# Graph attention and a two-part graph layer on one core: the attention matrix turned by a transposing DMA, weight splits spread out, and an own order for the last two units

## The chip, the core and the metric

One Trainium2 chip, one core of it. The metric is the device time of one launch, in microseconds (us). The median of several runs counts; every time below is in us.

## What is computed

128 graphs of 64 nodes, 384 features (D), 12 heads. Two residual blocks follow each other, each behind a layer norm with a ReLU:

```python
h = jnp.maximum(_layernorm(x, axis=-1), 0.0)
x = x + _L0_gnn_ref(h, adj, Wq, bq, Wk, bk, Wv, bv, beta)     # masked multi-head attention on the graph
h = jnp.maximum(_layernorm(x, axis=-1), 0.0)
x = x + _L1_gnn_ref(h, adj, Wl, bl, Ws, bs, Wr, br, ln_w, ln_b)   # two rounds of the layer below
def layer(h, params):
    u = jnp.einsum('bid,bjd->bij', h, h) / temper
    a = jax.nn.softmax(u, axis=-1)
    delta = a * adjacency_matrix
    attn = delta / (jnp.sum(delta, axis=-1, keepdims=True) + 1e-10)
    hl, hs, hr = h @ wl.T + b_l, h @ ws.T + b_s, h @ wr.T + b_r
    diag_a = jnp.diagonal(attn, axis1=1, axis2=2)
    ctx = (jnp.einsum('bij,bjd->bid', attn * upper, hl) + diag_a[..., None] * hs
           + jnp.einsum('bij,bjd->bid', attn * lower, hr))
    ...                       # layer norm of ctx, scale, shift, ReLU
```

## The kernel before, in words

**Units and stages.** The 128 graphs go through in 32 units of 4 graphs, 256 rows, two tiles of 128 rows (t = 0, 1), two graphs (gr) to a tile. Every product is made of three fp16 matmuls, of the high and low halves of its operands; each value is therefore split, as a rule by a cast on ACT (the high half) and a subtraction on POOL or DVE (the low half). The program is a software pipeline. Iteration i does the first block (project, scores, attend) of unit i, the first round of the second block (stage E) of unit i-1, the second round (stage F) of unit i-2, and the output of unit i-3. Iterations 4 to 29 are a loop on the chip; the first four real ones and the last five are written out. Iteration 32, in which no attention block is left, has an order of its own, called `seam`.

**Order.** There is no scheduler. Each engine has a `body(i)`, a list of calls in the order in which the engine issues them, and semaphores (a name and a count for each unit) tie the engines together. TensorE's results go to eight PSUM banks; the table FILLS fixes which group of matmuls fills which bank in which turn. In one iteration TensorE runs: three QK projections (L444), V (L454), transposes TF (L436), DE0 and DE1, scores S (L535), similarity U (L469), DE2, DF0 to DF5, DE3, the flip (L501), attend O (L557), DE4, DE5, CF, CE. DE and DF are the products with the stacked weights of stage E and F: k = 0, 1 the two graphs of tile 0 (L482), 2 the self term of tile 0 (L454), 3 to 5 the same for tile 1. CF and CE (L516) are the two context products, attn times hl or hr; all of them need both halves of the split `d_full`, which holds the product plus bias: DVE adds the bias (`weigh_full`, L1145), ACT casts the high half (`weigh_hi`, L700), POOL subtracts the low half (`weigh_lo`, L929).

**The attention of a graph layer** is made for both stages at once, four tiles of 128 by 128 (E of unit i-1, F of unit i-2). DVE takes the maximum (L1090), ACT the exponential, POOL multiplies by the adjacency (m_s, L914) and by the upper, lower and diagonal masks (ea, L920); DVE sums (`attention_sums`: easum L1098, den L1101, rden L1104). Then ACT scales (`attention_scale`, attn in fp32, L726), TensorE turns the four tiles with fp32 transposes into bank 7 (`flip_attention`, L501), ACT casts the high half of the turned matrix (`attention_hi`, aT, L738), and DVE subtracts the low half (`attention_lo`, L1118, one instruction with one operand in PSUM). DVE also makes the diagonal (`attention_diagonal`: diag_sum L1110, diag L1112), and the mask of the next unit's scores (`mask`: madd, L1190 and L1193).

**DVE's order around this** is DF0 to DF3, `attention_sums`, DF4, DF5 (the last into c_F), `attention_diagonal`, `mask`, DE3, `attention_lo`, the two halves of o (L1270), DE4. **POOL's** is ea, the low halves of DF0 and DF1, four small operations of a layer norm (`inverse_root`: L894, L897, L900, L905), the low halves of DF3 and DF4, that of DE3, the two additions x1 (L1026), that of DE4. **SP**, whose queue issues the transfers, sends the two transposes pT (L406), then adj, then a store of x_res (L422).

**At the start**, the nine weights 128 by 384 by 3 are split: high halves on ACT, low halves on DVE (`split_weights`, L1069); weights 6 to 8 in iteration 1, in one block of nine DVE instructions ahead of `attention_sums`. **At the end**, iteration 32 runs E of unit 31 and F of unit 30, iteration 33 runs F of unit 31 alone, in the order of `body`.

Of the kernel before, what the change touches and what calls it, by code (L numbers as in the profile page):

```python
# [30 lines left out]
P = 128  # L31
N = 64
# [25 lines left out]
def wround(r, which):  # L58
# [12 lines left out]
    + [("DE", 3), ("A", 0), ("O", 0), ("O", 1), ("DE", 4), ("DE", 5), ("CF", 0), ("CF", 1), ("CE", 0), ("CE", 1)]  # L71
)

FILLS_SEAM = (
    [("TF", 0), ("TF", 1), ("U", 0), ("DE", 0), ("DE", 1), ("DE", 2), ("DE", 3), ("DE", 4), ("A", 0), ("DE", 5)]
    + [("CE", 0), ("CE", 1)] + [("DF", k) for k in range(6)] + [("CF", 0), ("CF", 1)]
# [3 lines left out]
    "DF": (1, 4, 5, 2, 3, 6), "A": (7,), "O": (1, 4), "CF": (3, 6), "CE": (4, 7),  # L80
}
PER = {}
for _fill in FILLS:
# [4 lines left out]
       "U": 1, "A": 1}  # L88
# [12 lines left out]
    "attn": 1, "a_hi": 1, "exp0": 2, "p_hi": 2,  # L101
# [15 lines left out]
def build(nc, x, adj, weights, cols, rows, biases, beta, out):  # L117
    U = x.shape[0] // UG
    ctx = ExitStack()
    with ctx:  # L120
# [66 lines left out]
        attn = sb("attn", [P, 2 * T, 2, N])  # L187
        aT = sb("aT", [P, 2, 2 * T, P], F16)
# [56 lines left out]
        def fills_of(i):  # L245
            return FILLS_SEAM if is_last(i - 1) else FILLS
# [11 lines left out]
        def wait_bank(pe, i, g, k):  # L258

            at = fills_of(i).index((g, k))  # L260
            mine = BANK_OF[g, k]
            earlier_fills = [(f, 0) for f in reversed(fills_of(i)[:at])]
            for back in (1, 2, 3):
                earlier_fills += [(f, back) for f in reversed(fills_of(i - back))]
            for (pg, pk), back in earlier_fills:
                u = i - back - LAG[pg]
                if BANK_OF[pg, pk] == mine and (joint_live(u) if pg in "UA" else live(u)):
                    name, k_read = last_read(pg, pk)
                    pe.wait_ge(sem[name], due(name, u, k_read))
                    return  # L270

        def last_read(g, k):
# [4 lines left out]
                "U": ("u_exp", 1), "A": ("a_lo", 1),  # L277
# [11 lines left out]
        def iterations(eng, body, seam=None):  # L289
# [4 lines left out]
            for i in SPECIAL_LAST:  # L294
                (seam if seam is not None and is_last(i - 1) else body)(i)

# [5 lines left out]
        def _(sp):  # L302
# [29 lines left out]
            def turn_first_layer(uE):  # L332
                if live(uE - 1):
# [6 lines left out]
                  .then_inc(sem["hE_turned"], 16)  # L340

# [13 lines left out]
            def body(i):  # L355
# [42 lines left out]
                if live(i):  # L398
# [3 lines left out]
                    for t in range(T):  # L402
# [5 lines left out]
                          .then_inc(sem["p_turned"], 16)  # L408
                if is_first(i):
# [19 lines left out]
        def _(pe):  # L429
# [29 lines left out]
            def similarity(stage_, slot):  # L459


                h_ = hT[stage_]
# [24 lines left out]
            def weigh_sides(i, g, stage_, r, t, graphs):  # L487
                for gr in graphs:
                    wait_bank(pe, i, g, 3 * t + gr)
                    pe.nop(nofuse=True)  # L490
                    stack(ps(g, 3 * t + gr), r, hT[stage_], t, gr).then_inc(filled[g], 1)

            def weigh_self(i, g, stage_, r, t):
                wait_bank(pe, i, g, 3 * t + 2)
                dense(ps(g, 3 * t + 2)[:, 0:D], wround(r, 1), hT[stage_], t).then_inc(filled[g], 1)

            def flip_attention(i, v):
                wait_bank(pe, i, "A", 0)
# [836 lines left out]
```

## Time and profile before

| | |
|---|---|
| median of 3 runs | 1250.06 (1249.7 to 1250.41) |
| the profiled execution | 1253.45 |
| its span, first to last instruction or transfer | 1251.8 |
| TensorE (PE) busy | 1164.8, 93% of the span |
| POOL busy | 1028.0, 82% |
| DVE busy | 922.9, 74% |
| ACT busy | 732.6, 59% |
| PE's share of the chain that ended last | 90% |

The span is one execution; 1.65 us of its own time lie outside it, and it is 3.4 us above the median. "Busy" counts an instruction from start to end, and neighbouring instructions overlap a little, so a start to start distance is shorter than a duration. "PEclk" in a table by stretches is the granted TensorE clock, 1.00 for 2.4 GHz and 0.50 for 1.2 GHz. "Idle before" in brackets is the engine's idle time ahead of the row and, behind the arrow, what ended it.

### The profile page before, as it was taken

The numbers are of one execution on the slowest core, as the hardware profiler recorded it, in microseconds if no ns is written. First come the engines' busy times: TensorE is split into PE (matmuls) and PEld (weight loads), VectorE is DVE, ScalarE is ACT, GpSimd is POOL, SyncE is SP. The second block draws the span as 40 slices with busy tenths as digits, with TensorE's granted clock in tenths as the row PEclk, the third lists the DMA queues.
The fourth block names the chain that finished last, engine by engine and source line by source line (L and its number), as shares of the span: only waits on it lengthen the run. The fifth ranks groups of instructions, "written<-read, shape, count | busy, mean of one in ns | idle before, by whom it ended". The sixth has DMA issues, their size and how long they took to land.

```text
span 1251.8 us, 45451 instructions
## 1 busy us (share of the span) xinstructions
PE 1164.8 (93%) x16832; PEld 817.1 (65%) x16832; DVE 922.9 (74%) x2052; ACT 732.6 (59%) x1662; POOL 1028.0 (82%) x1271
## 2 busy tenths in 40 slices
PE   3559999999999999999999999999999999999674
PEld 2447677676677776766777767667777676667442
DVE  4766788777777877777778777777787777767544
ACT  3546665656666666566666665666666656655431
POOL 3768888898988888989888889998888899887642
PEclk9779999999999999999999999999999999999796
DMA  7856756555666555556665555666665555664211
GB/s 203 194 117 122 141 132 129 107 127 122 138 140 144 125 123 115 122 124 135 143 143 127 121 110 126 126 135 143 141 129 119 110 128 127 135 133 95 56 16 26
DMA packets 385404, 154.93 MB, mean 124 GB/s; under 512 B 340304, under 2 KB 377040, under 8 KB 385360
## 3 DMA queue, kind: packets, MB, share of 16 engines
q1 hardware_dynamic: 376656, 141.74, 52.2%
q0 software_dynamic: 8704, 12.58, 6.0%
q8 instruction: 29, 0.48, 0.2%
q14 instruction: 15, 0.12, 0.0%
HBM read 40.25 MB, written 25.17 MB: 52 GB/s over the span
## 4 chain that ended last, share of the span: by engine, by line
PE 90%; DVE 2%; POOL 2%; DMA 2%; issue 1%; ACT 1%; SPq 1%; POOLq 0%; DVEq 0%; ACTq 0%
PE bank L482 31%; PE bank L454 23%; PE bank L444 15%; PE bank L535 5%; PE bank L516 5%; PE bank L557 4%; PE bank L469 3%; PE bank L436 2%; PE bank L501 2%; DVE w_lo L1069 1%; DMA qx_both<-q_both 1%; DMA hT_A<-h_nat 0%; SPq L351 0%; DMA pT<-p_nat 0%; POOL p_nat L982 0%
## 5 line engine op out<-in xcount | busy, mean ns | idle before, releaser
L1145 DVE TENSOR_TENSOR d_full<-bank,bias_rows 128x384 f32<-128x384 f32 x256 | 142.4, 556 | 131.2 <-PE bank L482 130.6
L482 PE MATMUL bank<-w_hi,hT_E 128*64 128x384 f16 x1536 | 208.6, 333 | 4.8 <-issue 3.3
L482 PE MATMUL bank<-w_hi,hT_F 128*64 128x384 f16 x1536 | 202.4, 332 | 0.0
L444 PE MATMUL bank<-hT_A,w_hi 128*128 128x256 f16 x1152 | 192.8, 275 | 0.0
L444 PE MATMUL bank<-hT_A,w_lo 128*128 128x256 f16 x576 | 158.7, 275 | 18.3 <-DMA hT_A<-h_nat 18.3
L929 POOL TENSOR_TENSOR d_half_E<-d_full,d_half_E 128x384 f16<-128x384 f32 x128 | 124.4, 1048 | 18.7 <-ACT d_half_E L700 15.5
L482 PE MATMUL bank<-w_lo,hT_F 128*64 128x384 f16 x768 | 128.8, 330 | 0.6 <-issue 0.6
L482 PE MATMUL bank<-w_lo,hT_E 128*64 128x384 f16 x768 | 129.2, 331 | 0.0
L482 PEld LDWEIGHTS bank<-w_hi,hT_F 128*64 128x64 f16 x1536 | 88.5, 111 | 55.0 <-issue 19.7
L482 PEld LDWEIGHTS bank<-w_hi,hT_E 128*64 128x64 f16 x1536 | 89.4, 111 | 53.4 <-issue 20.1
L444 PEld LDWEIGHTS bank<-hT_A,w_hi 128*128 128x128 f16 x1152 | 113.4, 98 | 13.9
L929 POOL TENSOR_TENSOR d_half_F<-d_full,d_half_F 128x384 f16<-128x384 f32 x128 | 115.1, 929 | 7.6 <-ACT d_half_F L700 7.6
L745 ACT ACTIVATE p_nat<-s 128x768 f16<-128x768 f32 x64 | 53.5, 836 | 111.9 <-POOL s L974 111.9
L982 POOL TENSOR_TENSOR p_nat<-s,p_nat 128x768 f16<-128x768 f32 x64 | 104.7, 1656 | 13.9 <-ACT s L747 13.7
L454 PE MATMUL bank<-w_hi,hT_E 128*128 128x384 f16 x384 | 106.1, 332 | 2.5 <-issue 2.5
L454 PE MATMUL bank<-w_hi,hT_F 128*128 128x384 f16 x384 | 104.8, 328 | 0.0
L974 POOL TENSOR_TENSOR s<-s,s_max 128x768 f32<-128x768 f32 x64 | 101.2, 1627 | 4.2 <-DVE s_max L1170 4.1
L700 ACT CAST d_half_E<-d_full 128x384 f16<-128x384 f32 x128 | 64.1, 536 | 65.1 <-DVE d_full L1145 65.1
L454 PE MATMUL bank<-w_hi,hT_A 128*128 128x384 f16 x384 | 98.9, 326 | 0.0
L726 ACT ACTIVATE attn<-ea,rden 128x128 f32<-128x128 f32 x128 | 41.0, 390 | 89.5 <-POOL ea L920 72.0
L967 POOL TENSOR_TENSOR x_res<-x_res,param_rows 128x768 f32<-128x768 f32 x32 | 58.5, 1829 | 29.9 <-DVE y L1205 29.5
L946 POOL TENSOR_TENSOR z_nat<-z,z_nat 128x384 f16<-128x384 f32 x64 | 58.5, 914 | 30.0 <-ACT z L690 30.0
(131 smaller groups left out, 3218.8 us busy)
## 6 DMA issues: line engine op xcount, KB each, us to landing
v_dup<-v_both SPq DMA_DIRECT2D x128, 198.0 KB, 5.7
x_ln<-x SPq DMA_DIRECT2D x32, 384.0 KB, 3.9
x_res<-x SPq DMA_DIRECT2D x32, 384.0 KB, 3.6
qx_both<-q_both SPq DMA_DIRECT2D x128, 96.0 KB, 2.3
out<-x_res SPq DMA_DIRECT2D x32, 384.0 KB, 2.5
out<-y POOLq DMA_DIRECT2D x32, 384.0 KB, 6.9
adj<-adj SPq DMA_DIRECT2D x64, 64.0 KB, 2.3
adjs<-adj SPq DMA_DIRECT2D x31, 128.0 KB, 4.2
```

The costliest lines, as they stand in the source:

```text
L444: last = nc.tensor.matmul(out_ap, wh[:, w, c, m * P:(m + 1) * P], h_[:, c, hh, node0:node0 + nodes], start=(n == 0), stop=(n == 3 * C - 1))
L454: last = nc.tensor.matmul(out_ap, h_[:, c, hh, t * P:(t + 1) * P], wh[:, w, c, :], start=(n == 0), stop=(n == 3 * C - 1))
L482: last = nc.tensor.matmul(out[side * N:(side + 1) * N, 0:D], h_[:, c, hh, at], wh[:, wround(r, which), c, :], start=(n == 0), stop=(n == 3 ...
L516: last = nc.tensor.matmul(ps(g, t)[own, 0:D], aT[:, ah, slot + t, own], d_half[stage_][:, t, gr, dh, :], start=(n == 0), stop=(n == 2))
L535: last = nc.tensor.matmul(dst, qx[qh][:, c * UG + graph, slot:slot + 2, :].rearrange("p h q -> p (h q)"), k_half[kh][:, c, graph * N:(grap ...
L700: nc.scalar.copy(d_half[stage_][:, t, gr, 0, :], d_full[:, of, gr, :])\
L929: nc.gpsimd.tensor_tensor(d_half[stage_][:, t, gr, 1, :], d_full[:, of, gr, :], d_half[stage_][:, t, gr, 0, :], ALU.subtract)\
L946: nc.gpsimd.tensor_tensor(z_nat[:, :, 1, t, :], z1[:, t, :].rearrange("p (c d) -> p c d", c=C), z_nat[:, :, 0, t, :], ALU.subtract).then_i ...
L967: nc.gpsimd.tensor_tensor(x_res[:, :, :], x_res[:, :, :], param_rows[:, 0:1, :].to_broadcast([P, T, D]), ALU.add)\
L974: nc.gpsimd.tensor_tensor(rows_of, rows_of, s_max[:, t, :].unsqueeze(2).to_broadcast([P, PAIRS * G, N]), ALU.subtract).then_inc(sem["s_sub ...
L982: nc.gpsimd.tensor_tensor(p_nat[:, t, :, 1:3, :], s[:, t, :, :].rearrange("p a (g k) -> p a g k", g=G), p_nat[:, t, :, 0:4:3, :], ALU.subt ...
L1145: nc.vector.tensor_tensor(dst, ps(g, 3 * t + which)[:, 0:D], bias_rows[:, r, which // 2, :], ALU.add)\
```

## The change

1. **The turn.** `flip_attention` and bank group A leave TensorE. ACT's `attention_hi` now scales ea straight into an fp16 high half, untransposed (four instructions 128 by 128, where `attention_scale` stood); DVE's `attention_lo` forms the low half in four instructions `(ea * rden) - high`, whose two large operands both lie in SBUF; SP turns high and low halves of the four tiles with one DMA transpose of 128 by 1024 (`turn_attention`), behind the two pT transposes and ahead of adj. The context products wait for `a_turned`. ACT's cast of aT is gone.
2. **The weight splits.** Weights 6 to 8 are cast on ACT at an earlier place of iteration 1, and DVE's low halves are spread: weight 6 after the score sums of iteration 1, weight 7 behind DE4 there, weight 8 behind the second q/k pair of iteration 2.
3. **The end.** `ends()` takes the place of `seam` and of iteration 33 on all engines: E of unit 31 (L), F of unit 30 (M) and F of unit 31 are interleaved. F of unit 31 keeps its inputs in stage E's buffers (`h_of`, `c_of`). The output of M comes late, and in iteration 31 POOL does E's `inverse_root` ahead of F's.

```diff
 FILLS = (
...
-    + [("DE", 3), ("A", 0), ("O", 0), ("O", 1), ("DE", 4), ("DE", 5), ("CF", 0), ("CF", 1), ("CE", 0), ("CE", 1)]
+    + [("DE", 3), ("O", 0), ("O", 1), ("DE", 4), ("DE", 5), ("CF", 0), ("CF", 1), ("CE", 0), ("CE", 1)]
...
# SP
+            def turn_attention(v):
+                sp.wait_ge(sem["a_hi"], due("a_hi", v))
+                sp.wait_ge(sem["a_lo"], due("a_lo", v))
...
+                sp.dma_start_transpose(aT[:, span, :, :].rearrange("p t x i -> p (t x) i"),
+                                       attn[:, span, :, :, :].rearrange("p t x s j -> p (t x s j)"))\
+                  .then_inc(sem["a_turned"], 16)
...
# PE
-                if joint_live(v):
-                    flip_attention(i, v)
...
-                pe.wait_ge(sem["a_lo"], due("a_lo", v))
+                pe.wait_ge(sem["a_turned"], due("a_turned", v))
...
+            def ends():
+                transposes(M + 2, "TF", "F", c_s["E"], M)
+                similarity("E", T, L)
+                weigh_sides(L + 1, "DE", "E", 0, 0, (0,))
+                weigh_joint_end(L, M)
+                weigh_sides(L + 1, "DE", "E", 0, 0, (1,))
+                weigh_self(L + 1, "DE", "E", 0, 0)
+                weigh_sides(L + 1, "DE", "E", 0, 1, range(G))
+                weigh_self(L + 1, "DE", "E", 0, 1)
+                context(L + 1, "CE", "E", L, L, T)
+                weigh_sides(M + 2, "DF", "F", 1, 0, range(G))
+                weigh_self(M + 2, "DF", "F", 1, 0)
+                transposes(L + 2, "TF", "F", c_s["E"], L)
+                weigh_sides(M + 2, "DF", "F", 1, 1, range(G))
+                weigh_self(M + 2, "DF", "F", 1, 1)
+                weigh_joint_end(U, L)
+                weigh_sides(L + 2, "DF", "F", 1, 0, range(G))
+                context(M + 2, "CF", "F", M, L, 0)
+                weigh_self(L + 2, "DF", "F", 1, 0)
+                weigh_sides(L + 2, "DF", "F", 1, 1, range(G))
+                weigh_self(L + 2, "DF", "F", 1, 1)
+                context(L + 2, "CF", "F", L, U, 0)
...
# ACT
-            def attention_scale(v):
+            def attention_hi(v):
...
-                    last = nc.scalar.activation(attn[:, tile, :, :], ea[:, tile, 0:2, :], ACT.Identity,
+                    last = nc.scalar.activation(attn[:, tile, 0, :, :], ea[:, tile, 0:2, :], ACT.Identity,
                                                 scale=rden[:, tile:tile + 1])
...
# DVE
             def attention_lo(v):
                 dve.wait_ge(sem["a_hi"], due("a_hi", v))
-                span = joint_span(v)
-                nc.vector.tensor_tensor(aT[:, 1, span, :], ps("A", 0)[:, span.start * P:span.stop * P]
-                                        .rearrange("p (t i) -> p t i", i=P), aT[:, 0, span, :], ALU.subtract)\
-                    .then_inc(sem["a_lo"], 1)
+                for tile in joint_tiles(v):
+                    last = nc.vector.scalar_tensor_tensor(attn[:, tile, 1, :, :], ea[:, tile, 0:2, :], rden[:, tile:tile + 1],
+                                                          attn[:, tile, 0, :, :], ALU.mult, ALU.subtract)
+                last.then_inc(sem["a_lo"], 1)
...
                 if live(uF):
-                    weigh_full("DF", "F", 1, uF, 1, (1, 2))
+                    weigh_full("DF", "F", 1, uF, 1, (1,))
+                if joint_live(v):
+                    attention_lo(v)
+                if live(uF):
+                    weigh_full("DF", "F", 1, uF, 1, (2,))
...
-                if joint_live(v):
-                    attention_lo(v)
```

On DVE, in one iteration of the loop, between `attention_sums` and the first half of o, before:

```order
L1098 TENSOR_REDUCE easum<-m_s 128x4
L1101 SCALAR_TENSOR_TENSOR den<-esum,easum 128x4
L1104 RECIPROCAL rden<-den 128x4
L1145 TENSOR_TENSOR d_full<-bank,bias_rows 128x384
L1145 TENSOR_TENSOR c_F<-bank,bias_rows 128x384
L1110 TENSOR_REDUCE diag_sum<-ea 128x4
L1112 TENSOR_TENSOR diag<-diag_sum,rden 128x4
L1190 TENSOR_SCALAR madd<-adj 128x256
L1193 SCALAR_TENSOR_TENSOR madd<-adj,beta_col,madd 128x256
L1145 TENSOR_TENSOR d_full<-bank,bias_rows 128x384
L1118 TENSOR_TENSOR aT<-bank,aT 128x512
L1268 RECIPROCAL o_rsum<-bank 128x12
```

and the same place of the same engine in the change:

```order
L1128 TENSOR_REDUCE easum<-m_s 128x4
L1131 SCALAR_TENSOR_TENSOR den<-esum,easum 128x4
L1134 RECIPROCAL rden<-den 128x4
L1175 TENSOR_TENSOR d_full<-bank,bias_rows 128x384
L1148 SCALAR_TENSOR_TENSOR attn<-ea,rden,attn 128x128 x4
L1175 TENSOR_TENSOR c_F<-bank,bias_rows 128x384
L1140 TENSOR_REDUCE diag_sum<-ea 128x4
L1142 TENSOR_TENSOR diag<-diag_sum,rden 128x4
L1220 TENSOR_SCALAR madd<-adj 128x256
L1223 SCALAR_TENSOR_TENSOR madd<-adj,beta_col,madd 128x256
L1175 TENSOR_TENSOR d_full<-bank,bias_rows 128x384
L1298 RECIPROCAL o_rsum<-bank 128x12
```

The low half has moved from behind DE3's bias addition to a place ahead of DF5's (c_F), so that five instructions and DE3's addition now stand behind it, and it has become four instructions.

On DVE in iteration 1, from the layer norm statistics to the diagonal, in the change (the w_lo rows are the low halves of weights, named by the buffer where the weights land):

```order
L1110 BN_STATS stats<-x_ln 128x6 x2
L1114 BN_AGGR mv<-stats 128x2 x2
L1128 TENSOR_REDUCE easum<-m_s 128x2
L1131 SCALAR_TENSOR_TENSOR den<-esum,easum 128x2
L1134 RECIPROCAL rden<-den 128x2
L1148 SCALAR_TENSOR_TENSOR attn<-ea,rden,attn 128x128 x2
L1140 TENSOR_REDUCE diag_sum<-ea 128x2
L1142 TENSOR_TENSOR diag<-diag_sum,rden 128x2
```

Before, nine w_lo instructions stood between the second and the third of these rows; now none do.

On SP, one iteration of the loop in the change, from the pT transposes on (aT<-attn is the new transfer):

```order
L436 DMA_TRANSPOSE pT<-p_nat 128x12x128 x2
L368 DMA_TRANSPOSE aT<-attn 128x8x128
L326 DMA adj<-adj 64x4x64 x2
L454 DMA out<-x_res 128x2x384
L347 DMA x_res<-x 128x2x384
L355 DMA_TRANSPOSE hT_E<-z_nat 128x12x128
```

The transfers of adj and the store of x_res, which came right behind pT, are now queued behind the new transpose and its wait for the low half.

## Rows read from the trace of the kernel before

**Rows 1.** Table by stretch (PE, PEld, DVE, ACT, POOL busy; PEclk; DMA): one loop iteration.

```profile
560.20:596.00 35.80, 35.80 (x528) 25.18 (x526) 27.95 (x64) 22.37 (x51) 31.68 (x39) 1.00 0.60 129
```

**Rows 2.** Chain of waits that ended last (start, us, what): the flip in that iteration.

```profile
588.75 0.58 PE bank L501 x4
```

**Rows 3.** Timeline of PE: the product CE, twelve matmuls, six for each tile.

```profile
594.94 1.14 PE L516 MATMUL bank<-d_half_E,aT 128*64 128x384 f16 x12
```

**Rows 4.** Timeline of POOL, from ea's end to DE4's low half.

```profile
585.43 1.78 POOL L929 TENSOR_TENSOR d_half_F<-d_full,d_half_F 128x384 f16<-128x384 f32 x2
...
589.06 1.78 POOL L929 TENSOR_TENSOR d_half_F<-d_full,d_half_F 128x384 f16<-128x384 f32 x2
590.81 0.90 POOL L929 TENSOR_TENSOR d_half_E<-d_full,d_half_E 128x384 f16<-128x384 f32 x1
591.68 1.94 POOL L1026 TENSOR_TENSOR x_res<-hT_full,x_res 128x384 f32<-128x384 f32 x2
593.75 0.91 POOL L929 TENSOR_TENSOR d_half_E<-d_full,d_half_E 128x384 f16<-128x384 f32 x1
```

**Rows 5.** Timeline of ACT: attn's scaling, and the cast of DE3's high half.

```profile
585.79 1.27 ACT L726 ACTIVATE attn<-ea,rden 128x128 f32<-128x128 f32 x4 [2.67 <-POOL ea L920]
...
589.85 0.52 ACT L700 CAST d_half_E<-d_full 128x384 f16<-128x384 f32 x1
```

**Rows 6.** Timeline of DVE: DF5, the diagonal, the mask's second operation, DE3.

```profile
587.20 0.56 DVE L1145 TENSOR_TENSOR c_F<-bank,bias_rows 128x384 f32<-128x384 f32 x1 [0.92 <-PE bank L454]
...
588.12 0.16 DVE L1112 TENSOR_TENSOR diag<-diag_sum,rden 128x4 f32<-128x4 f32 x1
...
588.56 0.48 DVE L1193 SCALAR_TENSOR_TENSOR madd<-adj,beta_col,madd 128x256 f32<-128x256 f32 x1
588.96 0.55 DVE L1145 TENSOR_TENSOR d_full<-bank,bias_rows 128x384 f32<-128x384 f32 x1
```

**Rows 7.** Timeline of DVE: the mask's second operation in iteration 3, and the last diag.

```profile
121.86 1.17 DVE L1193 SCALAR_TENSOR_TENSOR madd<-adj,beta_col,madd 128x256 f32<-128x256 f32 x1
...
1232.10 2.66 DVE L1112 TENSOR_TENSOR diag<-diag_sum,rden 128x2 f32<-128x2 f32 x1
```

**Rows 8.** Timeline of POOL: its work while that last diag was waiting.

```profile
1230.78 3.96 POOL L929 TENSOR_TENSOR d_half_F<-d_full,d_half_F 128x384 f16<-128x384 f32 x4
```

**Rows 9.** Transfers: engine, operation, count, size of one, us from issue to landing.

```profile
out<-y POOLq DMA_DIRECT2D x32, 384.0 KB, 6.9
...
pT<-p_nat SPq DMA_TRANSPOSE x64, 3.9
```

**Rows 10.** Timelines of PE, POOL and DVE, iteration 1.

```profile
83.91 0.66 PE L501 MATMUL bank<-ident,attn 128*128 128x128 f32 x2 [8.90 <-ACT attn L726]
...
75.08 2.41 POOL L929 TENSOR_TENSOR d_half_E<-d_full,d_half_E 128x384 f16<-128x384 f32 x2
...
74.41 5.57 DVE L1069 SCALAR_TENSOR_TENSOR w_lo<-d_half_F,w_hi 128x384 f16<-128x384 f32 x4
```

**Rows 11.** Waits: engine, line, releaser: us in total, times, longest.

```profile
PE bank L516 <- DVE aT L1118: 3.7, 1, 3.7
PE bank L469 <- POOL hT_F L953: 3.5, 1, 3.5
```

**Rows 12.** Timelines of POOL and DVE: unit 30's output transfer, unit 31's output.

```profile
1229.91 1.29 POOL L960 DMA_DIRECT2D out<-y  x1 [5.53 <-ACT y L765]
...
1240.53 1.15 DVE L1201 SCALAR_TENSOR_TENSOR y<-c_F,mv_F,param_rows 128x384 f32<-128x384 f32 x2 [1.22 <-POOL rstd_F L900]
```

**Rows 13.** Timeline of PE and table by stretch: a stall of 1.96 and its surroundings.

```profile
60.12 0.20 PE L535 MATMUL bank<-k_hi,qx_both 128*128 128x64 f16 x1 [1.96 <-DMA qx_both<-q_both]
...
50.00:66.90 16.90, 11.64 (x154) 9.42 (x154) 8.31 (x17) 7.97 (x16) 12.91 (x13) 1.00 0.94 229
```

**Rows 14.** The same two views: a stall of 2.53, and the stretch behind it.

```profile
1117.08 0.34 PE L454 MATMUL bank<-w_hi,hT_E 128*128 128x384 f16 x1 [2.53 <-issue]
...
1118.20:1121.60 3.40, 3.40 (x24) 1.96 (x22) 0.69 (x2) 1.59 (x9) 3.32 (x3) 0.50 0.81 106
```

More of the change, by code:

```diff
@@ L243, in is_last, with h_of, c_of @@
             return isinstance(u, int) and u == U - 1
-        def fills_of(i):
-            return FILLS_SEAM if is_last(i - 1) else FILLS
+        M, L = U - 2, U - 1
+        ENDS = (
+            [("TF", 0, M), ("TF", 1, M), ("U", 0, L)] + [("DE", k, L) for k in range(6)]
+            + [("CE", 0, L), ("CE", 1, L)] + [("DF", k, M) for k in range(3)] + [("TF", 0, L), ("TF", 1, L)]
+            + [("DF", k, M) for k in range(3, 6)] + [("U", 0, U), ("DF", 0, L), ("DF", 1, L), ("CF", 0, M), ("CF", 1, M)]
+            + [("DF", 2, L)] + [("DF", k, L) for k in range(3, 6)] + [("CF", 0, L), ("CF", 1, L)]
+        )
+        def h_of(stage_, u):
+            return hT["E" if stage_ == "F" and is_last(u) else stage_]
+        def c_of(stage_, u):
+            return c_s["E" if stage_ == "F" and is_last(u) else stage_]
         def due(name, u, k=None):
@@ L287, in build, with iterations @@
         SPECIAL_LAST = range(U - 2, U + 3)
-        def iterations(eng, body, seam=None):
+        def iterations(eng, body, ends=None):
             for i in SPECIAL_FIRST:
@@ L294, in iterations @@
             for i in SPECIAL_LAST:
-                (seam if seam is not None and is_last(i - 1) else body)(i)
+                if ends is None or i not in (U, U + 1):
+                    body(i)
+                elif i == U:
+                    ends()
         def out_rows(u):
@@ L651, in _ @@
+            iterations(pe, body, ends)
         @block.scalar
@@ L798, in body @@
                     value_hi(u0, 0)
-                if live(uO) and not is_last(uF):
+                if live(uO):
                     clip(uO)
@@ L808, in body @@
                     split_weights(range(3, 6))
+                if is_first(uE):
+                    split_weights(range(6, 9))
                 if live(uE) and not is_first(uE):
@@ L994, in body @@
                     add_bias(u0)
-                if live(uO) and not is_last(uF):
+                if live(uO):
                     add_output(uO)
@@ L1040, in body @@
                     first_layer_lo(u0, 1)
+                if is_last(u0):
+                    inverse_root("E", uE)
                 if live(uF):
                     inverse_root("F", uF)
-                if live(uE):
+                if live(uE) and not is_last(u0):
                     inverse_root("E", uE)
@@ L1212, in body @@
                     query_key_lo(u0, 1)
-                if live(uO) and not is_last(uF):
+                if is_first(uF):
+                    split_weights((8,))
+                if live(uO):
                     output(uO)
```

251 lines of the change are left out of this document (122 added, 129 removed).

## The prediction

> **What bounds the kernel now.** I read the table by stretch first. In one iteration of the loop TensorE is busy 35.80 of 35.80 us at full clock, POOL 31.68, DVE 27.95 and ACT 22.37 [rows 1]. So an iteration is as long as TensorE's own work, and POOL has some four us to spare in it; the reader should see both, since the change takes work from TensorE and puts some into DVE, which shares its way to memory with POOL. Next the chain of waits: in the loop it is TensorE from end to end, and the four fp32 transposes of the flip are a piece of it, 0.58 us [rows 2]. Last the timelines around the place of the change. CE, the last work of an iteration, starts at 594.94 [rows 3]; its second tile, half of the twelve matmuls, at about 595.44, and it needs the low half of DE4, which POOL ends at 593.75 + 0.91 = 594.66 [rows 4]. POOL is only 0.8 ahead there.
>
> **The flip goes.** The 30 iterations from 2 to 31 lose 0.58 each on the path [rows 2]: -17.4 us; the flips outside them are counted with the start and the end. Without it CE's second tile wants to start at 594.86.
>
> **What takes its place, in one iteration.** I keep the clock of the iteration of rows 1. ACT's four operations stand where the scaling stood and end at 585.79 + 1.27 = 587.06 [rows 5]; I cost them as before. The cast of aT drops from ACT, at nothing, as ACT is a third idle. DVE's low half then has four operations 128x128 with two inputs in SBUF. No row shows that size. The neighbours are diag, 128x4, at 0.16, and the second mask operation, 128x256, at 0.48, of which 0.40 pass before the next one starts (588.56 to 588.96) [rows 6]. Half way is 0.32, or 0.24 from start to start; four make 3 x 0.24 + 0.32 = 1.04, between 0.4 and 1.7. They wait for ACT (587.06), and for POOL's running low half, which ends at 585.43 + 1.78 = 587.21 [rows 4]. With a signal they last until about 588.3. DF5's addition, which stood at 587.20 [rows 6], is now behind them, 1.1 later. With it move the diagonal, the mask and DE3's addition: diag from 588.12 to 589.2, the second mask operation from 588.56 to 589.7.
>
> **There they meet POOL.** Its next two low halves run from 589.06 to 590.84 [rows 4]. Before, the mask just came through ahead of them. What a meeting costs is to be seen twice: in iteration 3, where the second mask operation took 1.17 instead of 0.48, and at the end, where diag, 0.16 long elsewhere, took 2.66 [rows 7] while POOL went through four low halves, 0.99 each [rows 8]. DE3's addition itself reads PSUM, but stands behind all three. So:
> - At best, diag and the first mask operation slip in between the two low halves and only the second waits for 590.84. DE3's addition then starts 0.40 later, at 591.25, and ends at 591.8.
> - At worst, diag waits for both, as the last diag did; diag and the mask then take the 0.84 that they take now (588.12 to 588.96) from 590.84 on, and DE3 ends at 591.68 + 0.55 = 592.23.
>
> Behind that stand ACT's cast, 0.52 [rows 5], and on POOL the low half of DE3, 0.90, x1, 1.94, and the low half of DE4, 0.91 [rows 4]; DVE's o and DE4's addition lie beside x1 and are done in time. With 0.15 of signals that is 4.42. CE's second tile can start at 596.22 to 596.65 where TensorE wants 594.86: a wait of 1.36 to 1.79. I take the middle, 1.58, as both meetings were seen. It stands in the 29 iterations that have both stages: +45.8 us. An iteration becomes 35.80 - 0.58 + 1.58 = 36.8.
>
> The Trainium skill (SBUF — State Buffer, "Who interferes with whom") says that an operation of VectorE with two inputs in SBUF and one of GpSimd exclude each other for a whole instruction, and that issue order decides who waits. By that rule a blocked operation waits for one instruction; the mask of rows 7 agrees (1.17, about one low half more), the diag of rows 7 waited for more than one. By the rule alone diag waits for one low half and the first mask operation for the other, DE3's addition ends at 592.1 and the wait is 1.67, which makes the time 1270.
>
> **The transfer.** No row shows a transpose of 1024 columns; the nearest, pT, takes 3.9 [rows 9]. I take 3.9, from 588.3 on, so it lands at 592.2; CF, the first user, would start at 594.94 - 1.0 - 0.58 = 593.4 [rows 3] and now waits no longer than that. It costs nothing with a cover of 1.2 us; if it takes 6, CF waits 0.9, but that lies within the wait for CE behind it. On SP it goes ahead of adj and the store of x_res, whose issue waits for DVE's low half now. Adj is wanted by the mask of the next iteration, and the store by an output two iterations on: nothing.
>
> **The weight splits.** In iteration 1 TensorE stands for 8.90 us ahead of the flip, because the sums of the attention come behind nine low halves, the first four of which take 5.57 [rows 10]. In the changed order they do not. POOL's two low halves end at 75.08 + 2.41 = 77.5 [rows 10]; I let TensorE go on there, so 83.91 - 77.5 = 6.4 are won, between 4 and 8.9. I give back 0.7 where the next unit's chain of layer norm and transpose is then late: -5.7. The nine operations themselves now stand in gaps of DVE in iterations 1 and 2; were that cover gone, the dearest, 5.57 / 4 = 1.4 each [rows 10], would make 12.6 us.
>
> **The end.** Two waits of TensorE, 3.7 and 3.5 [rows 11], lie in iteration 33, where F of unit 31 runs alone; in the new order F of unit 30 lies beside them, so at most 7.2 are won. But unit 31's output uses y again and must wait until unit 30's has landed. That one is issued at 1229.91 [rows 12] and about 0.7 later in the new order; landing 6.9 later [rows 9] it frees y at 1237.5, and from y's start to the end of the span is 1251.8 - 1240.53 = 11.3 [rows 12]: the end comes at 1248.8, 3.0 earlier. Between 3.0 and 7.2 I take -5.0.
>
> **The sum.** -17.4 + 45.8 - 5.7 - 5.0 = +17.7 us. It is made on the profiled execution, 1253.45, of which 1.65 lie outside the span; the difference goes to the median, 1250.06, which is 3.4 lower: 1267.8. With the two ends of the wait and 2.5 for start and end it is 1259 to 1277. Break-even is a wait of 0.97 in each iteration.
>
> **Rivals.**
> - **DVE comes first: faster.** The four low halves of attn hold back POOL's small layer norm operations, which lie between its two pairs of low halves, 587.21 to 589.06 [rows 4], so POOL's low halves start later, and diag and the first mask operation pass ahead of them; only the second waits, for one low half. DE3's addition then ends 0.4 + 0.55 after that one, near 591.1, the wait is 591.1 + 4.42 - 594.86 = 0.7 and the time 1250.06 - 17.4 + 0.7 x 29 - 10.7 = 1242. For it: the new operations are short and many. Against it: POOL's small ones touch few columns and may pass between. The Trainium skill (SBUF — State Buffer, "Who interferes with whom") has it that issue order, not the shape, decides; by that rule this case holds wherever the new operations are issued ahead of POOL's small ones.
> - **No meeting counts: faster.** DE3's addition is 1.1 later and no more, ending at 588.96 + 0.55 + 1.1 = 590.6. With the same 4.42 behind it CE's second tile starts at 595.03, a wait of 0.2: 1250.06 - 17.4 + 0.2 x 29 - 10.7 = 1228. Against it: both rows 7.
> - **The stall reaches the clock: slower still.** TensorE's clock stayed at 1.00 around a stall of 1.96 [rows 13], but was 0.50 for 3.4 us behind one of 2.53 [rows 14], which at half speed costs 1.7. If the wait is 2.5, each of 29 iterations is 1.7 longer too: 1250.06 - 17.4 + 29 x 4.2 - 10.7 = 1344. Against it: the wait must be 0.7 longer than my worst.
>
> **How the numbers follow.** A measurement here can tell about 0.2%, 2.5 us. I give the likeliest case 0.58, of which 0.06 come out within 2.5 us of no change because the wait is nearer to one; DVE first 0.24, of which 0.02 do; no meeting 0.12; the clock 0.06. Faster: 0.22 + 0.12 = 0.34. Same: 0.08. Slower: 0.52 + 0.06 = 0.58. The time is that of the likeliest, 1267.8. The range takes in its own (1259 to 1277) and DVE first with the same 5 us on the low side, 1237; what is left out, no meeting and the clock, is 0.18.
>
> **What would show it.** Right: iterations of 36.5 to 37.0; idle time of TensorE ahead of CE's second tile, released by POOL's low half of DE4; diag or the mask of 0.8 us and more. Wrong: iterations under 35.8, with the diagonal at its old length; or a wait of CF for the transfer; or a granted clock under 1.00 in the loop. The start is right if the 8.90 of iteration 1 is 2 to 3, the end if from TensorE's last stage to the end of the span it is 3 to 7 shorter.

## The result and the profile after

The changed kernel takes 1264.55 us (median of 4 runs, 1262.31 to 1266.31), the kernel before 1249.88 beside it: a ratio of 1.0118, 95% interval 1.0097 to 1.0138, so 12 to 17 us slower. The forecast was 1267.8. The two profiled executions lie closer together, 1262.31 and 1253.45, spans 1260.7 and 1251.8: that of before was 3.6 above its median and that of after 2.2 below. With both put back, 8.9 + 3.6 + 2.2 makes the 14.7 of the medians. Two launches of the runs below took far longer than all others of their kernels, 1997.9 (the delay alone) and 5270.49 (the low half behind DE3), and the ratios are made without them.

The table by stretch of the changed kernel, two whole iterations of its loop, columns as in [rows 1]:

```profile
core 0: us, PE busy (x) PEld busy (x) DVE busy (x) ACT busy (x) POOL busy (x), PEclk, DMA share, GB/s
453.98:490.39 36.41, 35.36 (x525) 25.29 (x523) 29.23 (x67) 21.78 (x50) 31.51 (x40) 1.00 0.64 134
820.36:857.37 37.01, 35.39 (x525) 25.30 (x523) 29.66 (x67) 21.93 (x50) 31.71 (x41) 1.00 0.63 132
```

Against [rows 1] TensorE has 0.4 us less to do and the iteration is 0.6 or 1.2 longer: TensorE now waits for 1.05 and 1.62, at full clock. The loop has just these two kinds: of its 26 iterations 14 last 36.4 to 36.6 and 12 last 36.9 to 37.2, 36.73 in the mean, where before all but the first (36.71) lasted 35.81. For whom TensorE waits (engine, line, releaser: total, times, longest):

```profile
PE bank L540 <- POOL d_half_E L953: 31.7, 27, 1.7
...
PE bank L540 <- DMA aT<-attn: 4.7, 3, 3.8
...
PE bank L514 <- DVE k_lo L1209: 3.3, 11, 0.6
PE bank L514 <- DMA hT_E<-z_nat: 2.4, 3, 1.6
```

The first row is CE's second tile and POOL's low half of DE4, once in each iteration of the loop and once in iteration 30. Why POOL is late is in the timelines of a short iteration, first DVE's, then POOL's, then PE's:

```profile
480.97 1.14 DVE L1148 SCALAR_TENSOR_TENSOR attn<-ea,rden,attn 128x128 f16<-128x128 f32 x4 [0.78 <-ACT attn L758]
482.03 0.55 DVE L1175 TENSOR_TENSOR c_F<-bank,bias_rows 128x384 f32<-128x384 f32 x1
...
482.94 0.65 DVE L1142 TENSOR_TENSOR diag<-diag_sum,rden 128x4 f32<-128x4 f32 x1
483.51 0.28 DVE L1220 TENSOR_SCALAR madd<-adj 128x256 f32<-128x256 f32 x1
483.82 1.02 DVE L1223 SCALAR_TENSOR_TENSOR madd<-adj,beta_col,madd 128x256 f32<-128x256 f32 x1
484.76 0.54 DVE L1175 TENSOR_TENSOR d_full<-bank,bias_rows 128x384 f32<-128x384 f32 x1
```

```profile
482.66 1.90 POOL L953 TENSOR_TENSOR d_half_F<-d_full,d_half_F 128x384 f16<-128x384 f32 x2
485.93 0.91 POOL L953 TENSOR_TENSOR d_half_E<-d_full,d_half_E 128x384 f16<-128x384 f32 x1 [1.37 <-ACT d_half_E L732]
486.80 1.96 POOL L1047 TENSOR_TENSOR x_res<-hT_full,x_res 128x384 f32<-128x384 f32 x2
488.72 0.91 POOL L953 TENSOR_TENSOR d_half_E<-d_full,d_half_E 128x384 f16<-128x384 f32 x1
```

```profile
489.77 0.68 PE L540 MATMUL bank<-d_half_E,aT 128*64 128x384 f16 x6 [0.98 <-POOL d_half_E L953]
```

Read from below: TensorE stands 0.98 until POOL's last low half ends at 489.63. POOL began that chain 1.37 late, because DE3 was late. DE3's addition starts at 484.76, 30.78 after the iteration's start; in [rows 6] it was 28.75. And ahead of it stand diag, 0.65 instead of 0.16, which ends as POOL's first low half of DF does, and the mask's second operation, 1.02 instead of 0.48, which ends just after the second. The mask's first operation came through between at its old length.

A long iteration, the one that starts at 820.36, has another pattern (DVE, the last row POOL):

```profile
845.75 0.90 DVE L1131 SCALAR_TENSOR_TENSOR den<-esum,easum 128x4 f32<-128x4 f32 x1
...
850.23 0.84 DVE L1142 TENSOR_TENSOR diag<-diag_sum,rden 128x4 f32<-128x4 f32 x1
...
851.31 0.48 DVE L1223 SCALAR_TENSOR_TENSOR madd<-adj,beta_col,madd 128x256 f32<-128x256 f32 x1
851.71 0.55 DVE L1175 TENSOR_TENSOR d_full<-bank,bias_rows 128x384 f32<-128x384 f32 x1
...
845.73 1.78 POOL L953 TENSOR_TENSOR d_half_F<-d_full,d_half_F 128x384 f16<-128x384 f32 x2
```

Here den already met a low half of POOL, and what stands behind it up to diag is 0.9 later than in the short iteration; so diag meets the second low half of DF instead of the first, and the mask meets none. DE3's addition starts 31.35 after the iteration's start.

At the start and at the end (timeline of PE in iteration 1 and 2, then of DVE):

```profile
75.57 2.75 PE L581 MATMUL bank<-v_dup,pT 128*64 128x33 f16 x96 [2.70 <-DMA pT<-p_nat]
84.27 0.68 PE L540 MATMUL bank<-d_half_E,aT 128*64 128x384 f16 x6 [1.91 <-issue]
96.22 0.35 PE L514 MATMUL bank<-w_hi,hT_E 128*64 128x384 f16 x2 [1.59 <-DMA hT_E<-z_nat]
```

```profile
1249.89 1.15 DVE L1231 SCALAR_TENSOR_TENSOR y<-c_E,mv_F,param_rows 128x384 f32<-128x384 f32 x2 [3.06 <-DMA out<-y]
```

The 8.90 of [rows 10] have become 2.70, and new, smaller waits follow. From the span's start to the loop's first iteration it is 5.2 us less; from iteration 31 on to the end 7.0 less, though the last output waits 3.06 for the one before it to land. The loop and iteration 30 take 21.1 more: -5.2 + 21.1 - 7.0 = +8.9, the difference of the spans.

### The profile page after: what moved, and what is told of

Read it like the earlier page. It is cut to its first block and busy times, and to the rows that moved or that the text cites. A ratio compares the mean times of both kernels' runs of the same rounds, so it can differ in the third digit from the quotient of the medians.

```text
span 1260.7 us, 45374 instructions
## 1 busy us (share of the span) xinstructions
PE 1143.0 (91%) x16704; PEld 816.6 (65%) x16704; DVE 968.6 (77%) x2147; ACT 715.0 (57%) x1629; POOL 1025.8 (81%) x1271
## 5 line engine op out<-in xcount | busy, mean ns | idle before, releaser
L514 PE MATMUL bank<-w_hi,hT_E 128*64 128x384 f16 x1584 | 213.6, 331 | 9.3 <-DVE k_lo L1209 3.3
L514 PE MATMUL bank<-w_hi,hT_F 128*64 128x384 f16 x1488 | 193.4, 328 | 0.7 <-issue 0.7
L514 PE MATMUL bank<-w_lo,hT_E 128*64 128x384 f16 x792 | 136.9, 329 | 0.0
L514 PEld LDWEIGHTS bank<-w_hi,hT_E 128*64 128x64 f16 x1584 | 101.0, 111 | 52.0 <-issue 26.2
L953 POOL TENSOR_TENSOR d_half_F<-d_full,d_half_F 128x384 f16<-128x384 f32 x128 | 118.1, 942 | 6.0 <-ACT d_half_F L732 6.0
L514 PE MATMUL bank<-w_lo,hT_F 128*64 128x384 f16 x744 | 122.8, 326 | 0.0
L514 PEld LDWEIGHTS bank<-w_hi,hT_F 128*64 128x64 f16 x1488 | 84.8, 110 | 53.1 <-issue 20.1
L486 PE MATMUL bank<-w_hi,hT_F 128*128 128x384 f16 x372 | 101.5, 328 | 0.0
L758 ACT ACTIVATE attn<-ea,rden 128x128 f16<-128x128 f32 x128 | 41.0, 390 | 96.0 <-issue 50.8
L719 ACT ACTIVATE z_nat<-x_res,shift,rstd 128x384 f16<-128x384 f32 x64 | 44.8, 700 | 83.6 <-POOL shift L928 83.6
```

What stands on the lines that cost most here:

```text
L486: last = nc.tensor.matmul(out_ap, h_[:, c, hh, t * P:(t + 1) * P], wh[:, w, c, :], start=(n == 0), stop=(n == 3 * C - 1))
L514: last = nc.tensor.matmul(out[side * N:(side + 1) * N, 0:D], h_[:, c, hh, at], wh[:, wround(r, which), c, :], start=(n == 0), stop=(n == 3 ...
L719: nc.scalar.activation(z_nat[:, :, 0, t, :], x_res[:, t, :].rearrange("p (c d) -> p c d", c=C), ACT.Relu, bias=shift["1"][:, t:t + 1], sca ...
L758: last = nc.scalar.activation(attn[:, tile, 0, :, :], ea[:, tile, 0:2, :], ACT.Identity, scale=rden[:, tile:tile + 1])
L953: nc.gpsimd.tensor_tensor(d_half[stage_][:, t, gr, 1, :], d_full[:, of, gr, :], d_half[stage_][:, t, gr, 0, :], ALU.subtract)\
```

## The experiments

The theory to be tested, called "meeting" below: DE3 is late because operations of VectorE with two inputs in SBUF, pushed back by the attention's low half, each wait for one operation of GpSimd. Its rivals: "length" (DE3 is late only by what was put ahead of it) and "transfer" (the products wait for the turned attention). Ratios are to the kernel before, run beside each.

**The mask moved.** `mask(i + 1)` leaves its place behind the diagonal:

```diff
+                if live(u0):
+                    mask(u0)
                 if live(uE) and not is_first(uE):
                     weigh_full("DE", "E", 0, uE, 0, range(2))
...
-                if live(i + 1):
-                    mask(i + 1)
# SP
-                if live(i + 2) and not is_first(i + 2):
-                    sp.wait_ge(sem["madd"], due("madd", i + 1))
-                    load_adj0(i + 2)
+                if live(i + 1) and not is_first(i + 1):
+                    if live(i):
+                        sp.wait_ge(sem["madd"], due("madd", i))
+                    load_adj0(i + 1)
```

> The changed kernel with one edit: the two mask operations (0.29 and 0.48 us alone) leave their place behind the diagonal and are done for the unit of the same iteration, ahead of DE0's bias addition, where the trace of the change has VectorE idle; adj is loaded an iteration later to suit. Theory 'meeting' (in the change DE3 is late because the diagonal and the mask, pushed back by the attention's low half, each wait for one of GpSimd's two low halves of DF): only the diagonal still meets GpSimd, DE3's addition ends near 30.3 us after the iteration's start instead of 31.4, GpSimd no longer idles 1.4 us ahead of DE3's low half, TensorE's wait ahead of CE's second tile falls from 1.1 to 0.2 or less, iterations of 35.3 to 35.6, 1226 to 1235 us. Rival 'length' (DE3 is late by the sum of what stands ahead of it, no waiting for GpSimd): only the mask's own 0.7 us is won, iterations of 36.0, about 1245. Rival 'transfer' (the products wait for the turned attention): no gain, about 1264.

1229.42 us, ratio 0.9829 (0.9806 to 0.9851). Most iterations last 35.2, and TensorE hardly waits in them; its table by stretch over the length of one:

```profile
523.90:559.10 35.20, 35.18 (x524) 25.34 (x523) 28.74 (x67) 21.79 (x52) 31.45 (x40) 1.00 0.67 139
```

Diag still takes 0.65 there, and DE3's addition ends 30.1 after the start of its iteration (516.19). "Transfer" is out, and "length", which gave 1245, too. Five of its 26 iterations last over 36, three of them 36.2 or 36.3; one of these, DVE:

```profile
611.93 0.87 DVE L1132 SCALAR_TENSOR_TENSOR den<-esum,easum 128x4 f32<-128x4 f32 x1
...
616.38 0.84 DVE L1143 TENSOR_TENSOR diag<-diag_sum,rden 128x4 f32<-128x4 f32 x1
```

It is the pattern of the long iterations above: den met POOL.

**The low half left out.** The four operations of `attention_lo` go; the low half is set to zero once, and SP no longer waits for it.

```diff
-                if joint_live(v):
-                    attention_lo(v)
...
+            nc.vector.memset(attn[:, :, 1, :, :], 0.0).then_inc(sem["a_lo"], 1)
```

> The changed kernel without the four low-half operations of the attention on VectorE: the low half is left out (zeroed once), all transfers and products stay. Theory 'meeting': the diagonal and the mask come through ahead of GpSimd's low halves again, as in the kernel before; DE3's addition ends at 29.3 after the iteration's start, no wait of 0.3 or more ahead of CE, iterations of 35.2 to 35.4, 1222 to 1230 us. Rival 'length': four operations, 1.15 us, are won on DE3, with which TensorE's wait of 1.0 to 1.35 goes too, same time; this run does not tell these two apart. Rival 'transfer': the transfer remains, so TensorE's wait stays, about 1264.

1220.34 us, ratio 0.9765 (0.9732 to 0.9799). The transfer is as before and costs nothing in the loop. Diag is 0.16 long again, but the meeting is not gone as I expected: the mask's second operation takes 0.48 in only ten of the 26 iterations of the loop. In the other 16 it meets POOL's low half and takes 1.17 to 1.24, and in 13 of these den met POOL too; one of them, DVE and POOL:

```profile
641.46 0.88 DVE L1131 SCALAR_TENSOR_TENSOR den<-esum,easum 128x4 f32<-128x4 f32 x1
...
644.75 1.17 DVE L1223 SCALAR_TENSOR_TENSOR madd<-adj,beta_col,madd 128x256 f32<-128x256 f32 x1
...
644.73 1.97 POOL L952 TENSOR_TENSOR d_half_F<-d_full,d_half_F 128x384 f16<-128x384 f32 x2
```

DE3's addition is 1.0 to 1.5 late in these 16, and still TensorE does not wait ahead of CE anywhere in the loop; it waits ahead of DE0, for at most 0.8, and comes to CE later itself. The 16 last 35.4 to 36.0, the other ten 35.1 to 35.3. So a meeting by itself costs little; with the low half's length beside it, DE3 is 2.0 late or more, and CE waits.

**The kernel before, with a delay alone.** Three reductions that nobody reads go into the kernel before, in front of DF5's addition:

```diff
                 if live(uF):
-                    weigh_full("DF", "F", 1, uF, 1, (1, 2))
+                    weigh_full("DF", "F", 1, uF, 1, (1,))
+                if live(u0) and live(uF):
+                    dve.wait_ge(sem["ea"], due("ea", v))
+                    for n in range(3):
+                        nc.vector.tensor_reduce(spare[:, 4 * n:4 * n + 4], ea[:, 0:4, n, :], AX_X, ALU.add)
+                if live(uF):
+                    weigh_full("DF", "F", 1, uF, 1, (2,))
```

> The kernel before, with its flip, and three reductions of 128x4x64 ahead of DF5's bias addition on VectorE, 0.41 us each (the kind that was never seen longer beside GpSimd), whose results nobody reads: 1.2 us of delay with nothing else of the change. Theory 'meeting': the diagonal or the mask takes 0.6 to 1.0 longer, DE3's addition ends 1.9 to 2.5 later, TensorE waits 0.5 to 0.9 ahead of CE's second tile, iterations of 36.4 to 36.9, 1264 to 1280 us. Rival 'length': DE3's addition ends 1.2 later, GpSimd's low half of it 0.5 later, which CE's reserve of 0.8 covers: iterations of 35.8, 1250 us.

1254.07 us, ratio 1.0023 (1.0007 to 1.0039), iterations of 35.81. My expectation was wrong, but not the theory: the delay did not take place. DVE's timeline:

```profile
586.50 1.06 DVE L1258 TENSOR_REDUCE spare<-ea 128x4 f32<-128x256 f32 x3
587.49 0.56 DVE L1146 TENSOR_TENSOR c_F<-bank,bias_rows 128x384 f32<-128x384 f32 x1
```

The reductions fell into the 0.92 us in which DVE waits for DF5 anyway [rows 6], and DF5's addition came at its old place. The low half of the change does not fit in there, since it waits for ACT until 0.8 later [rows 5].

**The same delay behind DF5's addition.**

```diff
                 if live(uF):
                     weigh_full("DF", "F", 1, uF, 1, (1, 2))
+                if live(u0) and live(uF):
+                    dve.wait_ge(sem["ea"], due("ea", v))
+                    for n in range(3):
+                        nc.vector.tensor_reduce(spare[:, 4 * n:4 * n + 4], ea[:, 0:4, n, :], AX_X, ALU.add)
```

> The kernel before with the three unread reductions of 0.41 us behind DF5's bias addition instead of ahead of it (ahead of it they filled the 0.9 us in which VectorE waits for DF5 anyway, and delayed nothing). From start to start they take 0.33 each, so diagonal, mask and DE3 come 1.0 us later, with nothing else of the change. Theory 'meeting': diag starts at 28.9 after the iteration's start, under GpSimd's low half of 28.85 to 29.76; diag and mask wait, DE3's addition ends near 31.4 instead of 29.3, TensorE waits 0.5 to 0.8 ahead of CE's second tile, iterations of 36.3 to 36.7, 1264 to 1276 us. Rival 'length': DE3's addition ends at 30.3, GpSimd's low half of it is 0.3 later, which CE's reserve covers: iterations of 35.8, 1250 us.

1268.58 us, ratio 1.0147 (1.012 to 1.0173), iterations of 36.45. In 15 of the loop's 26 TensorE is idle for 0.28 to 0.44 ahead of CE's second tile, less than the 0.5 to 0.8 expected; in the other 11 a good part of the wait stands ahead of DE0 instead. With neither the transfer nor the new low half, and with the flip, DVE shows the pattern of the changed kernel:

```profile
595.64 0.58 DVE L1113 TENSOR_TENSOR diag<-diag_sum,rden 128x4 f32<-128x4 f32 x1
596.14 0.28 DVE L1191 TENSOR_SCALAR madd<-adj 128x256 f32<-128x256 f32 x1
596.46 1.02 DVE L1194 SCALAR_TENSOR_TENSOR madd<-adj,beta_col,madd 128x256 f32<-128x256 f32 x1
597.40 0.55 DVE L1146 TENSOR_TENSOR d_full<-bank,bias_rows 128x384 f32<-128x384 f32 x1
```

A delay of 1.0 us of a kind that GpSimd does not hold makes DE3 2.1 late and the kernel 18 us slower. This is the run that shows the cause: the place of the mask and the diagonal in GpSimd's time, not what delayed them.

**The low half behind DE3**, where the kernel before had its own:

```diff
-                if joint_live(v):
-                    attention_lo(v)
...
                 if live(uE):
                     weigh_full("DE", "E", 0, uE, 1, (0,))
+                if joint_live(v):
+                    attention_lo(v)
```

> The changed kernel with the four low-half operations of the attention moved back behind DE3's bias addition, where the kernel before had its low half. Theory 'meeting': the diagonal and the mask pass as before and DE3 ends near 29.3, but the four operations now meet GpSimd's second low half of DF and what follows; they end 31.8 to 34.3 after the iteration's start, the transfer lands 3.0 later, and TensorE waits 1.7 to 4 us for it ahead of CF, with the clock at risk: 1280 to 1340 us. Rival 'length': the four take 1.15 from 29.3 on, the transfer lands at 33.5, CF waits 0.4 and CE nothing: iterations of 35.6, about 1235 us.

1300.71 us, ratio 1.04 (1.0379 to 1.0421), iterations of 37.7, some of 38.5. Now the low half itself meets POOL, and the transfer is late for CF; DVE, PE, and the stretch behind:

```profile
609.39 2.80 DVE L1148 SCALAR_TENSOR_TENSOR attn<-ea,rden,attn 128x128 f16<-128x128 f32 x4
...
615.83 1.17 PE L540 MATMUL bank<-d_half_F,aT 128*64 128x384 f16 x12 [2.56 <-DMA aT<-attn]
616.80 1.92 PE L540 MATMUL bank<-d_half_E,aT 128*64 128x384 f16 x12
...
617.00:618.60 1.60, 1.60 (x12) 0.82 (x8) 0.61 (x1) 0.80 (x2) 1.43 (x3) 0.52 0.52 195
```

The four take 2.80 instead of 1.14. Behind the stall of 2.56 shown TensorE's granted clock is near 0.50, as in [rows 14], and CE takes 1.92 and not 1.14. That happened in four of the loop's 26 iterations; in the other 22 a stall of 2.45 to 2.57 left the clock at 1.00. The 37.7 are thus the stall alone. Where the clock falls, that iteration and the next are 0.7 to 0.9 longer each. Of the two places the change has the better one.

**den taken away too.** The run with the mask moved, and the small term of den added up by the reduction:

```diff
# ACT, behind the exponentials
+                act.wait_ge(sem["u_exp"], due("u_exp", v))
+                nc.scalar.activation(m_s[:, span, N], esum[:, span], ACT.Identity, scale=1e-10).then_inc(sem["esc"], 1)
...
# DVE, easum now over N + 1 columns
-                nc.vector.scalar_tensor_tensor(den[:, span], esum[:, span], 1e-10, easum[:, span], ALU.mult, ALU.add)\
...
-                nc.vector.reciprocal(rden[:, span], den[:, span]).then_inc(sem["rden"], 1)
+                nc.vector.reciprocal(rden[:, span], easum[:, span]).then_inc(sem["rden"], 1)
```

> The run with the mask ahead of DE0, and one more edit: den (the sum of the weighted exponentials plus 1e-10 times the plain sum, an operation of VectorE with two inputs in SBUF, 0.16 us alone) is gone; ScalarE writes 1e-10 times the plain sum as a 65th column beside the 64 that VectorE adds up anyway. Theory 'meeting': in that run five of some 26 iterations of the loop last 36.2 to 36.3 and the others 35.2, and in the long ones it is den that waits for a whole low half of GpSimd; without it all last 35.1 to 35.3, 1219 to 1225 us. Rival: the long iterations come from the transfers or from the layer norms; they stay, about 1229 us.

1224.65 us, ratio 0.9806 (0.9783 to 0.983). From iteration 5 to 29 all last 35.1 to 35.4: the long ones are gone, which settles what they came from. Diag takes 0.91 or 0.92 in most of them. (Iteration 4 took 39.0 in this profile, with a stall of 2.34 that the profile puts down to issue; what made it stays open.) The gain in time over the run with the mask alone, 4.8, is as large as expected, but the two intervals overlap.

**The diagonal behind DE3 as well.**

```diff
-                if joint_live(v):
-                    attention_diagonal(v)
...
                 if live(uE):
                     weigh_full("DE", "E", 0, uE, 1, (0,))
+                if joint_live(v):
+                    attention_diagonal(v)
```

> The run with the mask ahead of DE0 and without den, and the diagonal moved behind DE3's bias addition, so that the last two-input operation that still met GpSimd's low half (diag, 0.65 instead of 0.16 us) no longer stands ahead of DE3. If the loop there is bound by TensorE's own work (iterations of 35.2 in which it hardly waits), nothing is won: 1222 to 1227 us, iterations 35.1 to 35.3. Rival: diag's meeting still costs its 0.5 us in each iteration, 1210 to 1213.

1219.95 us, ratio 0.976 (0.9711 to 0.981), less than I expected and more than the rival had. The loop is flat now, 35.10 for most iterations instead of 35.25:

```profile
570.00:605.10 35.10, 35.10 (x524) 24.86 (x522) 28.73 (x65) 22.18 (x51) 31.48 (x40) 1.00 0.64 139
```

So the last meeting still cost 0.1 to 0.15 in an iteration, not 0.5: TensorE was nearly, but not quite, the bound. The gain shows in the iterations; the intervals of the two times overlap. Of the versions that keep the low half this one has the shortest median, 2.4% below the kernel before and 3.5% below the change (1219.95 to 1264.55).

**Parts of the change alone.** First the turn: SP's transfer, ACT's and DVE's halves, the flip gone, splits and end as before.

```diff
-                if joint_live(v):
-                    flip_attention(i, v)
...
+                if joint_live(v):
+                    turn_attention(v)
```

> The kernel before with the first part of the change alone, the turn by the transfer with its operations on ScalarE, VectorE and SyncE; weight splits, iterations 32 and 33 in the order of before. If the three parts add up as forecast: iterations of 36.4 to 37.2 as in the change, the stall of 8.9 us in iteration 1 as before, the end as before: the change's 1264.5 plus 10.7, 1271 to 1280 us. Rival: the splits and the end's order win nothing, 1262 to 1267; or they win more than 11, over 1280.

1279.4 us, ratio 1.024 (1.0212 to 1.0268); iterations of 36.4 to 37.2 but for the first (38.3), 36.76 in the mean, as in the change. TensorE waits three times for the transfer outside the loop, 12.0 us together, where the change has 4.7. Then the weight splits alone:

```diff
# DVE
+                if is_first(uF):
+                    split_weights((8,))
...
                 if is_first(uE):
+                    split_weights((6,))
...
-                if is_first(uE):
-                    split_weights(range(6, 9))
                 if joint_live(v) and not is_last(uF):
                     attention_sums(v)
...
+                if is_first(uE):
+                    split_weights((7,))
```

> The kernel before with the second part of the change alone, the spread weight splits; flip, iterations 32 and 33 as before. The turn alone made 1279.4, the whole change 1264.5, so splits and end together are worth about 15 there. If the stall of 8.9 us in iteration 1 is the splits' doing, it falls to 2 to 4, iterations of the loop stay at 35.81, and the time is 1241 to 1246. Rival: the stall is only moved (to the flip's other input or to iteration 2), 1249 to 1251.

1245.58 us, ratio 0.9976 (0.9953 to 0.9999), a gain of 4.5 with an interval that just leaves no change out. The stall ahead of the flip is smaller than the 2 to 4 expected:

```profile
75.22 0.66 PE L501 MATMUL bank<-ident,attn 128*128 128x128 f32 x2 [1.75 <-ACT attn L726]
```

Taken together: turn +29.1, splits -4.5, the whole +14.7. That leaves -9.9 for the order of the end, with what the three do to each other; the end was not run by itself.

## Why the prediction was right, and where it was off

- **The flip.** Put at 0.58 an iteration. Where nothing waits any more, 35.10 against 35.81 [rows 1], it was 0.71: 0.1 too low, 4 us over 30 iterations.
- **The low half's length.** Forecast 1.04 for the four operations; 1.14 was measured, ending at 482.11 - 453.98 = 28.1 after the start, as forecast (588.3 - 560.2). The rows around a size not yet seen bounded it well.
- **The meeting** was the likeliest case, and it is what happened; the delay alone put into the kernel before shows it as the cause. The rival "DVE comes first" did not occur: POOL's small operations kept their times (the longest 0.76, before 0.77), though the low halves of attn had started first, at 480.97 against 481.17, and POOL's low halves of DF began 28.7 after the start against 28.85 before. "No meeting counts" is what one gets without the low half or with the mask elsewhere: operations still meet there, but CE's second tile hardly waits for it.
- **The wait it makes** is the term that was mis-sized: 1.36 to 1.79 forecast, 1.58 taken. CE's second tile starts 0.49 behind the first where nothing is late; it started 1.63 behind it in the short iteration shown and 2.00 in the long one, 1.14 and 1.51 late, and 1.32 in the mean of the loop. (The idle times of the profile, 0.98 and 1.35, count from the end of the first tile's last matmul, which is 0.16 later.) I let the mask's second operation take another 0.40 behind POOL's low half before DE3's addition starts; it was 0.20. From the end of that addition to CE's second tile it was 4.47, against 4.42. The worst end, diag waiting for both low halves, never came in the loop: in both kinds each waiting operation waited for one. The Trainium skill (SBUF — State Buffer, "Who interferes with whom") has it so, that the later one blocks for the whole instruction of the other; the loop's rows agree (diag 0.65 and 0.84), the last diag of the kernel before, 2.66 [rows 7], does not. It started under the second of POOL's four low halves and ended with the fourth; these took 1.34 to 1.37 each and started 0.87 apart, where the working had 0.99 each.
- **What stands beside it was missed**, and made up for it. An iteration was forecast at 36.8 and is 36.73 in the mean, but by other terms: 35.81, -0.71 for the flip (forecast -0.58), +1.32 for CE's second tile (+1.58), +0.27 for DE0 (nothing), and 0.04 of smaller ones. DE0 is a second wait: in the short iteration shown the transpose hT_E starts 0.7 later, since the layer norm behind POOL's chain is later, lands 9.38 after the start instead of 8.76, and DE0 begins at 9.71 instead of 9.58; in the others of the loop it begins 0.08 to 0.62 later. The profile puts most of it down to k_lo, but where hT_E lands 0.20 later DE0 begins 0.21 later.
- **The second kind of iteration was missed.** In the short iteration shown den starts 0.13 ahead of POOL's low half (479.17 and 479.30), in the long one 0.03 behind it (845.75 and 845.73). That den could meet POOL in nearly half of the iterations was not in the working, though the kernel before had it: den took 0.84 at 118.5, in iteration 2 (to which the first row of [rows 7] belongs as well, not to iteration 3). In iteration 4 the kernel before even had the pattern of the change: behind a stall of 0.55 diag took 0.63, the mask's second operation 1.01, and DE3's addition came 1.87 late.
- **The transfer** cost nothing in the loop, as forecast: 3.1 us to landing at 31.6, against 33.2 where CF wants it. Outside the loop it does cost: 3.85 of TensorE's time in the last E stage.
- **The start** was put at -5.7 for iteration 1. Up to iteration 2 the profiles give -8.2, and 4.5 was gained in time by the splits alone; the stall became 2.70, within the 2 to 3 forecast, though what it waits for is now pT. **The end** was put at -5.0 and gave -7.0 in the profiles, from iteration 31 on. The last output waits for the one before it, as forecast.
- **The sum** came out near the median in part by luck. By parts the forecast's +17.7 is -5.7 up to iteration 2, +2.0 for iterations 2 and 3, +26.0 for the loop, +1.0 for iteration 30 and -5.6 from iteration 31 on. The profiles give -8.2, +3.0, +23.1, -2.0 and -7.0, together +8.9, so every part but iterations 2 and 3 was put too dear. In iteration 30 the stall of 2.53 and the slow clock behind it [rows 14] had shrunk to a stall of 0.66 at full clock, which nothing in the working foresaw. The other 5.8 of the 14.7 between the medians come from where the two profiled executions lie against their medians, and no trace shows in which stretch.
- **The clock** stayed at 1.00 in the loop. With the low half at its other place the case is there, but in four of 26 iterations and not in each; where it is, it costs about 1.5 over two iterations, near the 1.7 of the rival.

## What to carry to other kernels

Before an operation is put into a slot of VectorE, look at what stands behind it and at what GpSimd does at the time to which that moves: here 1.1 us of new work made DE3's addition 2.0 late, because two operations lost their clear passage, and moving 0.8 us of the mask to a stretch in which GpSimd is free turned 1.2% slower into 1.7% faster. Small operations with two inputs in SBUF are as exposed as large ones (0.16 became 0.65 to 0.92), so a sum that a reduction can make alongside can be worth more than its own length. What a meeting costs is what it makes the bounding engine wait: with DE3's addition 0.7 to 1.0 late, as in most iterations of the run with the mask moved, CE's second tile was at most 0.06 late; with 2.0 to 2.2, as in the short iterations of the change, it was 1.1 to 1.2 late. A delay put in for a test must be seen in the trace to have delayed something.

## What the runs showed of the hardware

- A reduction is not held by GpSimd: three of 128x4x64 took 1.06 us beside its low halves, 0.33 from start to start. The Trainium skill (SBUF — State Buffer, "Who interferes with whom") states that on this chip a tensor_reduce never contends; the row agrees.
- The transpose of 128x1024 in fp16 landed 3.1 us after its issue, pT 3.8 and hT_E 4.6 (medians of the changed kernel), so a third fewer columns save 0.7 to 1.5 us, and SP was busy with its issue for 1.24.
- Without the four fp32 transposes, and with no wait left, an iteration was 0.71 us shorter, where the chain had shown 0.58 for them.
